# A decoder layer on 8 cores: the Hadamard product of each feed-forward item in rounded passes, with a subtraction on VectorE between the items

## What was changed

The Hadamard matrix is copied once to a rounded tile, `had_r`, by ScalarE (its entries are 1 and -1). ScalarE's copy of the turned item now writes a rounded high part, and a new VectorE subtraction, `turned_lo`, makes the low part from PSUM. The float32 product becomes two rounded passes, high and low, and waits for the low part. `turned_lo(p - 1)` stands at the head of VectorE's turn p, ahead of `rows_hidden(p)` and behind the splits of turn p - 1; item 0's stands behind `add_delta(1)`, the last item's behind `hidden_lo(0, range(2, 4))`.

```diff
--- before.py
+++ after.py
@@ -99,7 +99,7 @@
         "of_ready ot_hi_done ot_lo_done y1_ready x1_done "
         "cq_ready q2_done cs_ready clip_done cexp_done cav_ready "
         "rz_done on_done bo_done cot_hi cot_lo y2_ready ystats_done yaggr_done ysc_step yg_done xb_done x2_done "
-        "mask_step rs_step gamma_done rows_ready rsilu_done rhf_done turned ht_done hd_ready odd_done near_step "
+        "mask_step rs_step gamma_done rows_ready rsilu_done rhf_done turned ht_done ht_lo_done had_done hd_ready odd_done near_step "
         "fly_step hid_hi_done hid_lo_done y3_ready out_ready out_done").split()
 
 
@@ -132,7 +132,7 @@
         xn = sb("xn", [T, NB, D])
         xt = [sb(f"xt_{part}", [P, KC, PT], F32R) for part in ("hi", "lo")]
         ident = sb("ident", [P, P])
-        had = sb("had", [P, P])
+        had, had_r = sb("had", [P, P]), sb("had_r", [P, P], F32R)
         fold_q, fold_v = sb("fold_q", [P, P]), sb("fold_v", [P, P])
         gamma, beta = sb("gamma", [T, D]), sb("beta", [T, D])
         bv = sb("bv", [KP, D])
@@ -170,7 +170,7 @@
         hid = [over("hid_hi", "stage", 2 * FT * PT, [P, FT, PT], F32R), over("hid_lo", "stage", FT * PT, [P, FT, PT], F32R)]
         rows_h = stage[0:T, 10752:10752 + 2 * HC].rearrange("t (i n) -> t i n", n=HC)
         gs = stage[0:T, 11264:11264 + 2 * HC].rearrange("t (b n) -> t b n", b=2)
-        ht = stage[:, 11776:11776 + 2 * PT].rearrange("p (b n) -> p b n", b=2)
+        ht = [over(f"ht_{part}", "stage", at, [P, 2, PT], F32R) for part, at in (("hi", 11776), ("lo", 12352))]
 
         bank = [scope.enter_context(nc.psum_tensor(f"bank{n}", [P, 512], F32)) for n in range(8)]
 
@@ -471,8 +471,9 @@
 
             def hadamard(p):
 
-                pe.wait_ge(s["ht_done"], p + 1)
-                pe.matmul(bank[4 + p % 2][:, PT:2 * PT], had[:], ht[:, p % 2], start=True, stop=True).then_inc(s["hd_ready"], 1)
+                pe.wait_ge(s["ht_lo_done"], p + 1)
+                pe.matmul(bank[4 + p % 2][:, PT:2 * PT], had_r[:], ht[0][:, p % 2], start=True, stop=False)
+                pe.matmul(bank[4 + p % 2][:, PT:2 * PT], had_r[:], ht[1][:, p % 2], start=False, stop=True).then_inc(s["hd_ready"], 1)
 
             def down(j, quad, out, parts=range(4), d=slice(0, D), alone=False):
 
@@ -583,7 +584,7 @@
 
             pe.wait_ge(s["cexp_done"], HQ * TILES)
             pe.wait_ge(s["xt_lo_done"], 3)
-            pe.wait_ge(s["had_in"], 16)
+            pe.wait_ge(s["had_done"], 1)
             for p in range(len(ITEMS)):
                 if p == TS - 1:
                     transpose_x(2, 1, out_bank(1, 1))
@@ -717,7 +718,7 @@
                 act.wait_ge(s["turned"], p + 1)
                 if p >= 2:
                     act.wait_ge(s["hd_ready"], p - 1)
-                act.activation(ht[:, p % 2], bank[4 + p % 2][:, 0:PT], ACT.Copy).then_inc(s["ht_done"], 1)
+                act.activation(ht[0][:, p % 2], bank[4 + p % 2][:, 0:PT], ACT.Copy).then_inc(s["ht_done"], 1)
 
             def odd(p):
 
@@ -813,6 +814,9 @@
             cross_exp(5)
             x_hi(0)
 
+            act.wait_ge(s["had_in"], 16)
+            act.activation(had_r[:], had[:], ACT.Copy).then_inc(s["had_done"], 1)
+
 
             act.activation(fence_act[:], ones[0:1, 0:1], ACT.Silu)
             split_hi("f4", 0)
@@ -958,6 +962,12 @@
                     dve.wait_ge(s["turned"], p - 1)
                 dve.scalar_tensor_tensor(out=rows_h[:, p % 2], in0=bank[p % 4][0:T, HC:2 * HC], scalar=HSCALE, in1=gs[:, p % 2],
                                          op0=ALU.mult, op1=ALU.mult).then_inc(s["rhf_done"], 1)
+
+            def turned_lo(p):
+                dve.wait_ge(s["ht_done"], p + 1)
+                if p >= 2:
+                    dve.wait_ge(s["hd_ready"], p - 1)
+                dve.tensor_tensor(ht[1][:, p % 2], bank[4 + p % 2][:, 0:PT], f32(ht[0][:, p % 2]), ALU.subtract).then_inc(s["ht_lo_done"], 1)
 
             def near(p):
 
@@ -1107,10 +1117,12 @@
             delta_statistics(1)
             delta_gamma(1)
             add_delta(1)
+            turned_lo(0)
             statistics(2, 1)
             for p in range(2, len(ITEMS)):
                 if p == TS - 1:
                     x_lo(1)
+                turned_lo(p - 1)
                 rows_hidden(p)
                 if p == 2:
                     flies(0)
@@ -1123,6 +1135,7 @@
                 for name, half in LATE_SPLITS.get(p, ()):
                     split_lo(name, half)
             hidden_lo(0, range(2, 4))
+            turned_lo(len(ITEMS) - 1)
             flies(len(ITEMS) - 1)
             level(8, 1, 0)
             hidden_lo(1)
```

## What the kernel has to compute

```python
def fwht(x):                       # along the last axis, n = 2048, times 1/sqrt(n)
    h = 1
    while h < n:
        xb = x.reshape(-1, n // (2 * h), 2, h)
        a, b = xb[:, :, 0, :], xb[:, :, 1, :]
        x = jnp.stack([a + b, a - b], axis=2).reshape(-1, n)
        h *= 2
    ...
up_gate = jnp.einsum('bsd,hd->bsh', x, W1)
up_lin = jnp.einsum('bsd,hd->bsh', x, W3)
hidden = fwht(jax.nn.silu(up_gate) * up_lin)
out = jnp.einsum('bsh,dh->bsd', hidden, W2)
...
x = x + self_attention(layernorm(x))
x = x + cross_attention(layernorm(x), ctx, mask)
x = x + ffn(layernorm(x))
```

## Where the time went without the edit

| | |
|---|---|
| time, median of 3 runs | 204.39 us (202.72 to 204.96) |
| profiled execution | 203.76 us, span 202.2 us on its slowest core (5) |
| spans of the 8 cores | 196.7 to 202.2 us |
| granted clock of TensorE on them | 0.983 to 1.0 |
| busy TensorE / VectorE / ScalarE / GpSimd | 190.4 / 139.8 / 99.2 / 23.3 us |
| chain that ended last | TensorE 76%, VectorE 8%, DMA 8%, ScalarE 4% |
| Hadamard products (L475) | 16 of 128x224 float32, recorded as 32 matmuls |

### Its profile

The page is one execution under the profiler, slowest core; times in us unless marked ns, Lnnn a source line. Parts: engine busy times, 40 slices in busy tenths (PEclk is TensorE's granted clock), DMA queues, the critical chain, the costliest instruction groups (busy, mean ns, idle before and its releaser), DMA issues.

```text
span 202.2 us, 3893 instructions; the slowest of 8 cores (196.7 to 202.2 us)
## 1 busy us (share of the span) xinstructions
PE 190.4 (94%) x1578; PEld 153.9 (76%) x1578; DVE 139.8 (69%) x258; ACT 99.2 (49%) x183; POOL 23.3 (12%) x40
## 2 busy tenths in 40 slices
PE   8797999799999999999997899999999899999994
PEld 8696778688877787879776777777777677677773
DVE  0847359987777574976789387798787979868202
ACT  0645674767672734564456333365667462813000
POOL 1300000553155001600012000200000000000000
PEclk9999999999999999999999579999999999999999
DMA  5799959999944001940786000500689000000101
GB/s 147 162 197 259 259 194 256 309 231 202 231 93 163 3 0 23 234 161 3 200 216 212 3 0 3 202 7 0 207 293 327 7 0 0 0 3 0 45 0 45
DMA packets 10244, 24.78 MB, mean 123 GB/s; under 512 B 2039, under 2 KB 3543, under 8 KB 10228
## 3 DMA queue, kind: packets, MB, share of 16 engines
q1 hardware_dynamic: 9700, 24.45, 44.3%
q10 hardware_dynamic: 528, 0.10, 0.3%
HBM read 24.08 MB, written 0.46 MB: 121 GB/s over the span
## 4 chain that ended last, share of the span: by engine, by line
PE 76%; DVE 8%; DMA 8%; ACT 4%; issue 2%; SPq 0%; DVEq 0%
PE bank L84 18%; PE bank L85 17%; PE bank L86 17%; PE bank L435 6%; DVE slot_lo L849 4%; PE bank L349 4%; PE bank L420 3%; DMA raw<-in_wk 3%; PE bank L475 3%; DMA raw<-in_wq 2%; DMA x<-in_x 2%; ACT slot_hi L621 2%; PE bank L391 2%; PE bank L469 1%; PE bank L399 1%
## 5 line engine op out<-in xcount | busy, mean ns | idle before, releaser
L849 DVE TENSOR_TENSOR slot_lo<-raw,slot_hi 128x1024 fp32r<-128x1024 f32 (+1 forms) x40 | 48.4, 1222 | 12.6 <-ACT slot_hi L621 12.5
L621 ACT ACTIVATE slot_hi<-raw 128x1024 fp32r<-128x1024 f32 (+1 forms) x40 | 40.6, 1031 | 6.0 <-DMA raw<-in_wk 3.6
L84 PE MATMUL bank<-slot_hi,xt_hi 128*112 128x512 f32 x88 | 38.8, 440 | 0.2 <-DVE slot_lo L849 0.2
L85 PE MATMUL bank<-slot_lo,xt_hi 128*112 128x512 f32 x88 | 34.8, 395 | 0.0
L86 PE MATMUL bank<-slot_hi,xt_lo 128*112 128x512 f32 x88 | 34.7, 394 | 0.0
L84 PE MATMUL bank<-slot_hi 128*128 128x376 f32 (+1 forms) x56 | 21.2, 379 | 0.1
L85 PE MATMUL bank<-slot_lo,slot_hi 128*128 128x376 f32 (+1 forms) x56 | 20.2, 361 | 0.0
L86 PE MATMUL bank<-slot_hi,slot_lo 128*128 128x376 f32 (+1 forms) x56 | 20.1, 360 | 0.0
L86 PEld LDWEIGHTS bank<-slot_hi,xt_lo 128*112 128x112 f32 x88 | 15.5, 176 | 5.1
L84 PEld LDWEIGHTS bank<-slot_hi,xt_hi 128*112 128x112 f32 x88 | 15.5, 176 | 4.3 <-issue 0.5
L85 PEld LDWEIGHTS bank<-slot_lo,xt_hi 128*112 128x112 f32 x88 | 15.6, 177 | 3.2
(11 more groups left out here) (117 smaller groups left out, 335.6 us busy)
## 6 DMA issues: line engine op xcount, KB each, us to landing
raw<-in_f SPq DMA_DIRECT2D x16, 512.0 KB, 6.8
raw<-in_g SPq DMA_DIRECT2D x8, 512.0 KB, 5.3
raw<-in_ctx SPq DMA_DIRECT2D x4, 375.0 KB, 6.1
raw<-in_wq SPq DMA_DIRECT2D x4, 256.0 KB, 4.8
raw<-in_wk SPq DMA_DIRECT2D x2, 512.0 KB, 6.0
raw<-in_wv SPq DMA_DIRECT2D x2, 512.0 KB, 6.8
raw<-in_xk SPq DMA_DIRECT2D x2, 512.0 KB, 5.8
raw<-in_wo SPq DMA_DIRECT2D x8, 128.0 KB, 6.6
```

Of the source, the lines that this page charges most:

```text
L84: pe.matmul(out, w[0], m[0], start=start, stop=False, **kind)
L85: pe.matmul(out, w[0], m[1], start=False, stop=False, **kind)
L621: act.activation(hi, src, ACT.Copy).then_inc(s["split_hi"], 1)
L849: dve.tensor_tensor(lo, src, f32(hi), ALU.subtract).then_inc(s["split_lo"], 1)
```

## Measured

Run time went up by 5.0%.

The changed kernel takes 214.46 us (median, 212.78 to 215.56) against 204.17 us (202.72 to 204.96): ratio 1.0505, 95% interval 1.0411 to 1.06. It is slower by 10.3 us. The profiled execution has a span of 212.4 us on its slowest core, 5, the same core as in the profile before.

A forecast was written before the change was run, and what follows sets the result against it. TensorE was taken to set the feed-forward pace, with the change adding a loop through VectorE: 1.0 + 2.7 + 3.0 + 1.5 + 0.8 + 2.0 + 2.5 = 13.5 us, TensorE's saving included, giving 217.5 us, between 212.5 and 221.0.

The forecast's parts named there:

- TensorE saves little: Hadamard products on TensorE: two rounded passes replace two float32 matmuls, saving 0.16 to 0.19 us an item, 3 us at most.
- the slowdown is a loop, and unequal: Feed-forward stage: each product waits for a VectorE subtraction behind the previous item's butterflies and the splits; no slack carries over.
- The turn with two butterfly levels and two splits: Feed-forward turn whose splits start 3.25 us after the product: 6.1 us against 3.37, 2.7 us more.
- Those with two levels and one split: Two feed-forward turns with two butterfly levels and one weight split on VectorE: 1.5 us more each.
- the one with one level and two splits: Feed-forward turn with one butterfly level and two weight splits on VectorE: 1.5 us more.
- the first items: Start of the feed-forward stage, behind the layer-norm work on VectorE: 2.5 us more.
- the part behind the last product: The kernel's tail after the last Hadamard product: keeps its length.
- Light turns: Five feed-forward turns: 3.53 us each, 0.2 us more than the old pace, 1.0 us together.
- The turn with the widest butterfly: Feed-forward turn in which VectorE runs its widest butterfly: 0.8 us more.
- The turn put at 2.0 us: Feed-forward turn of item 14, whose split waits behind ScalarE's hidden copies: 2.0 us more.
- The turn to the product of item 10: Feed-forward turn given no term of its own; counted among the rest, as even.
- the last turn: Turn to the last Hadamard product, given no term of its own; counted among the rest, as even.

## Afterwards

### Why the kernel became slower, and where the prediction was right and wrong

**The cause.** A turn is the way from one Hadamard product to the next, and there are 16 products. Each Hadamard product now waits for a VectorE subtraction that stands in VectorE's list behind the butterflies of the item before and behind the weight splits; those butterflies need the previous product. So the way from product to product leads through VectorE, and the wait cost TensorE 10.7 us in eight places on the core that ended last. With the wait kept and the subtraction cut to one column the kernel took 212.48 us (4.6% above before, interval 3.7 to 5.4%); with the subtraction kept at full width (out of SBUF) and nobody waiting for it, 203.35 us (0.4% below before, interval 0.9% below to 0.2% above). With the subtraction moved ahead of the weight splits from item 2 to item 14, and nothing taken out, it took 206.78 us (2.1% above before, interval 1.2 to 3.0%). So the splits standing in the loop made more than half of the loss: 7.7 of the 10.3 us by the medians, 2.95 of 5.05 percentage points by the ratios. The way from the turn of item 0 to the last product, on the slowest core of each profile, went from 52.5 to 62.4 us with the change and was 56.9 with the move. Part of what the move gives back can be the clock, which after the change fell on four of eight cores in this stage (below) and with the move on none. What is left was not taken apart by a run. TensorE's waits there are 3.7 us for the subtraction, where the layer norm, butterflies or hidden copies still stand ahead of it, and 2.4 us for two other VectorE operations.

**Right: TensorE saves little.** The prediction gave the rounded product at most 0.19 us an item, 3 us in all. With both passes reading the high part and no subtraction, it took a light turn from 3.34 to 3.17 us and the kernel to 202.17 us (0.75% below before, interval 0.2 to 1.3%). So the rounded product itself is not what costs. With the wait in place none of this shows, as the prediction said.

**Right: the slowdown is a loop, and unequal.** The prediction said that each product waits for a subtraction behind VectorE's work on the item before, so that a heavy turn is no longer made good by light ones. The turn with two butterfly levels and two splits was put at 2.7 us longer; it grew from 3.37 to 5.91 us, by 2.54. Those with two levels and one split, put at 1.5 each, grew by 1.33 and 1.38; the one with one level and two splits, put at 1.5, by 1.37; the first items, put at 2.5, by 1.60 + 1.08 - 0.08 = 2.60 us. That the part behind the last product keeps its length was right too: 23.0 us before, 22.8 after.

**Wrong in size: the terms of the other turns.** The prediction added up to 13.5 us and gave 217.5 us; the way from the turn of item 0 to the last product grew by 9.96 us on the slowest core, and the time was 214.46 us. Nearly every term was too large; none of the large errors went the other way. Light turns (one split and no wider butterfly, five of them) were put 0.2 us longer each; four took 3.34 or 3.35 us as before, and the one to the product of item 3 grew by 0.14. A light turn had been added up from recorded durations (1.82 + 1.23 + 0.48 = 3.53 us). But VectorE started its next instruction 1.14 us after a split that is recorded at 1.22, the subtraction's start led to the product's in 0.43 us, and the split began 1.77 us after the product: 1.77 + 1.14 + 0.43 = 3.34. That this is just the old length is a coincidence: without the wait for the subtraction such a turn took 3.17 us. The turn with the widest butterfly grew by 0.28 us, not 0.8: it was 1.18 us from the product to that butterfly, 2.00 from there to the subtraction and 0.44 to the next product, 3.62 against 3.34 before. The turn put at 2.0 us grew by 1.26, from 3.95 to 5.21: the 2.0 fits a charge against the usual pace of 3.35, which that turn did not have before. The turn to the product of item 10 became shorter, from 4.27 to 3.49 us: before, VectorE came late there with the operation that the turning needs, and TensorE stood still for 0.69 us; after, TensorE had already waited for it one step earlier. The prediction had counted it as even, and so too the last turn, which became 0.17 us shorter.

**Missing: the clock.** The prediction had no term for it. On four of the eight cores the longest wait was followed by a lower granted clock; on the other four, after waits of the same length, it stayed at 1.00. TensorE of one of the four, core 4, timeline:

```profile
163.46 0.37 PE L475 MATMUL bank<-ht_hi,had_r 128*128 128x224 f32 x1 [2.42 <-DVE ht_lo L970]
163.67 0.32 PE L476 MATMUL bank<-ht_lo,had_r 128*128 128x224 f32 x1
163.79 0.63 PE L84 MATMUL bank<-slot_hi,xt_hi 128*112 128x512 f32 x1
164.22 0.63 PE L85 MATMUL bank<-slot_lo,xt_hi 128*112 128x512 f32 x1
...
168.32 0.27 PE L475 MATMUL bank<-ht_hi,had_r 128*128 128x224 f32 x1
```

Between 165 and 167 us its granted clock was 0.50, which is 1.2 GHz, and the turn took 4.86 us where the core without the fall took 3.49: 1.4 us lost. The slowest core in the profiled execution was not one of the four, so this is not in its 9.96 us. In the three other executions the slowest core had a mean granted clock of 0.984 where this one had 0.992, so a fall may be in their times; this is not shown.

**The order of VectorE's list.** The Trainium skill, in "TensorE: Matmul & The Clock Gate", in the table under its title, gives VectorE and ScalarE a queue that is a strict first-in, first-out. The trace agrees: the high part that the subtraction needs was written by 162.94 us, and the subtraction started at 165.50, directly behind two splits that TensorE was not waiting for. The same place says that TensorE's queue can pull weight loads ahead of running matmuls. The trace agrees: for the last Hadamard product, which waited for nothing, the load is recorded from 189.41 us, the product from 189.63, and a matmul that runs from 189.41 to 189.80 is under way meanwhile.

### What to carry to other kernels

An operation that a busy engine takes over is priced by what stands ahead of it in that engine's list between the signal that it waits for and the one that it gives, not by its own duration: here 0.38 us of work cost up to 2.54 us in one turn. Before adding a wait, follow it back until it meets itself; if it does, the slack of one turn no longer pays for a heavy next one, and work that is not awaited yet goes behind the new operation. Sum such a loop from start to start of the rows, and charge each turn against its own length before, not against the usual one.

### What the runs showed of the hardware

A rounded pass of 224 columns starts 0.11 us after the one before when nothing waits. When the first pass had waited for VectorE, even too briefly to be listed as idle time, the second started 0.20 to 0.22 us after it, at a granted clock of 1.00, in the changed kernel and in that with the subtraction ahead of the splits:

```profile
151.98 0.37 PE L475 MATMUL bank<-ht_hi,had_r 128*128 128x224 f32 x1
152.19 0.28 PE L476 MATMUL bank<-ht_lo,had_r 128*128 128x224 f32 x1
```

So a wait that is just met takes back about 0.1 us of the saving of 0.17. The likely reason is the weight load (PEld), which is held by the same wait: after a wait it starts with the product, without one 0.22 us ahead of it.

```profile
148.63 0.19 PEld L475 LDWEIGHTS bank<-ht_hi,had_r 128*128 128x128 f32 x1 [0.35 <-DVE ht_lo L970]
...
189.41 0.19 PEld L475 LDWEIGHTS bank<-ht_hi,had_r 128*128 128x128 f32 x1
```

No run tried this by itself. A wait of about 2.4 us was followed by a fall of the granted clock from 2.4 to 1.2 GHz for some 3 us, on four of eight cores in the changed kernel and on five of eight with the one-column subtraction; on the other cores it was not. Waits of up to 1.5 us, in the kernel with the subtraction ahead of the splits, and of 1.75 to 1.80 us in the changed kernel, were followed by no such fall on any core in this stage. That the wait is the cause was not tried by itself.
